# Weighted sums of edge groups in three graph convolutions: the running total is added by an identity product on PE, not by an addition on DVE

## The chip, the cores and the metric

One Trainium2 chip, and the kernel runs on one of its cores. The metric is the device time of one execution in microseconds. The engines are named as in the profile: PE (TensorE), DVE (VectorE), ACT (ScalarE), POOL (GpSimd) and SP (SyncE, which issues DMAs here).

## The reference

The program is a chain of ten graph layers on 3125 nodes and 100000 edges (src, dst), with a feature width of 64. The first three layers are transformer convolutions; they are the only ones that the change touches:

```python
kj = k[src] + e                        # e = eattr @ We, per edge
alpha = jnp.sum(q[dst] * kj, axis=-1) / jnp.sqrt(jnp.float32(C))
m = jax.ops.segment_max(alpha, dst, num_segments=n)
a = jnp.exp(alpha - m[dst])
s = jax.ops.segment_sum(a, dst, num_segments=n)
a = a / (s[dst] + 1e-16)
vj = v[src] + e
out = jax.ops.segment_sum(a[..., None] * vj, dst, num_segments=n)
```

The first two have two heads of 32 channels, the third one head of 64. Five graph attention layers, another one, and a layer of eight heads follow them; all of these are left as they are.

## The kernel before

`sort_edges` sorts the edges by their destination into groups. The nodes lie in 25 blocks of 128, one node per partition. A group holds 128 rows of up to G = 4 edges; all edges of a row have the same destination, and all rows of a group belong to one block. There are 240 groups per convolution, each block having a run of them. `attend_rows` (from line 949) goes through the groups once per convolution and keeps, for the block at hand, a running maximum per row of logits and the running sums of weighted values, 66 columns (two heads of 32 channels and a count) or 65 (one head). When the maximum rises, the old sums are scaled down by an exponential: the usual online softmax.

Five engines run one and the same loop over the groups, `pipeline`, as a hand-written software pipeline: body i does stage 0 of group i, stage 1 of group i-1, and so on, and `on(k)` says whether stage k has a group. The loop is unrolled by RING = 4, the number of slots of most buffers, and jumps back once in four groups. The order of the work on an engine is that of its body; between engines every step waits on a counting semaphore, and `past(g, n)` leaves a wait out for the first n groups.

What the engines do in one body, in their order:

- DVE (`@block.vector`): the one-hot matrix hot16 of destinations (L1223), snap, the running counts of edges (L1231, for group i-3), offers with the group's maximum (L1239, i-2), pairs (L1248), run_max (L1255), prod (L1262), ex_in (L1270), raw (L1275), the weighted values wval (L1279, i-3), source(0), logit, source(1), top, source(2) (L1215, L1289, L1293, i-1), then the addition of the running sums at L1302 (i-3), and diff (L1308, i-2).
- PE (`@block.tensor`): cand, the transposes of top (L1119), queries and edge terms (L1127, L1128), the transposes of stage 0 (L1134, L1135), half of the counting products into ps_count (L1108), the maximum's product ps_max (L1144), the other half, and the sum: G fp32 products of hot with wval into ps_sum (L1154, i-3). PE waits for diff of the group before ahead of cand.
- ACT (`@block.scalar`): turned, away and hot (L1169, L1171, L1175), old, which is the sums of the group before times ex (L1183, i-3, one instruction per head), the two distances and the Relu that make the last one-hot columns (L1189, L1191, L1196), and the exponentials ex and wval's last column (L1201, L1205, i-2).
- POOL: four indirect gathers per group (L1087), three groups ahead.
- SP: the loads of records, and seven bodies behind, the stores of sums (L1067) and of the counts snap (L1072).

The buffer sums has four slots; group g writes slot g mod 4 and reads that of g-1 through old. The tile old and the PSUM tile ps_sum exist once. Semaphores around the change: summed (PE's sum of a group is done), scaled (old is there, once per head), merged (sums of a group are in their slot), sums_kept (a store of sums has landed), weighted (wval is there). `wait_apart` waits on a semaphore by an instruction of its own that also counts up a semaphore that nobody reads.

Of the kernel before, what the change touches and what calls it, by code (L numbers as in the profile page):

```python
# [23 lines left out]
ALU = mybir.AluOpType  # L24
ACT = mybir.ActivationFunctionType
# [11 lines left out]
G = 4  # L37
RING = 4
# [19 lines left out]
def wait_apart(eng, sem, value, carrier):  # L58

    eng.wait_ge(sem, value)  # L60
    eng.sem_inc(carrier, 1)
# [12 lines left out]
def past(i, n):  # L74

    return not isinstance(i, int) or i >= n
# [872 lines left out]
def attend_rows(nc, st, sh, table, q_table, held_sums, records, graph, got_in, calls, w_edge, totals, third):  # L949
# [10 lines left out]
    H, C, VW, ROW, AW = sh.heads, sh.c, sh.vw, sh.row, sh.aw  # L960
# [7 lines left out]
    with ExitStack() as ctx:  # L968
        def sb(name, shape, dt=F32):
            return ctx.enter_context(nc.sbuf_tensor(f"{name}_{nc.next_id()}", shape, dt))  # L970
# [28 lines left out]
        old = sb("old", [P, VW])  # L999
        sums = sb("sums", [P, RING, VW])  # L1000
# [6 lines left out]
        ps_sum = psum("ps_sum", [P, 512])  # L1007
# [7 lines left out]
        with phase(nc, *names) as (block, sems):  # L1015
            s = dict(zip(names, sems))
# [86 lines left out]
            def _(pe):  # L1103
# [8 lines left out]
                def body(i, slot, on):  # L1112
                    if on(2):
                        g = i - 2
# [6 lines left out]
                    if on(1):  # L1121
                        g, sl = i - 1, (slot - 1) % RING
                        pe.wait_ge(s["turned_ready"], g + 1)
                        if past(g, 2):
# [4 lines left out]
                                  stop=True).then_inc(s["q_ready"], 1)  # L1129
# [6 lines left out]
                    if on(2):  # L1136
                        g, sl = i - 2, (slot - 2) % RING
# [9 lines left out]
                    if on(3):  # L1147
                        g, sl = i - 3, (slot - 3) % RING
                        pe.wait_ge(s["hot_ready"], g + 1)
                        pe.wait_ge(s["weighted"], g + 1)  # L1150
                        if past(g, 1):
                            pe.wait_ge(s["merged"], g)
                        for t in range(G):
                            m = pe.matmul(ps_sum[:, 0:VW], hot[:, sl, :], wval[:, sl % 2, t, :, :].rearrange("p h c -> p (h c)"),  # L1154
                                          start=t == 0, stop=t == G - 1)
                        m.then_inc(s["summed"], 1)

                pipeline(pe, body)

            @block.scalar  # L1160
            def _(act):
                act.wait_ge(s["start"], 6)

                def body(i, slot, on):
                    if on(0):
                        act.wait_ge(s["turns_ready"], i + 1)
                        if past(i, RING):
                            act.wait_ge(s["maxed"], i - (RING - 1))
                        act.activation(turned[:, slot, :, :], ps_turn[:, 0:2 * P].rearrange("p (k e) -> p k e", k=2),  # L1169
                                       ACT.Identity).then_inc(s["turned_ready"], 1)  # L1170
                        act.activation(away[:, slot, :], ps_turn[:, 0:P], ACT.Identity, scale=-BIG,  # L1171
                                       bias=st.big[:, 0:1]).then_inc(s["away_ready"], 1)
                        if past(i, RING):
                            act.wait_ge(s["summed"], i - (RING - 1))
                        act.activation(hot[:, slot, :], hot16[:, slot, :], ACT.Identity).then_inc(s["hot_ready"], 1)  # L1175
                    if on(3):
                        g, sl = i - 3, (slot - 3) % RING
                        if past(g, 1):
                            act.wait_ge(s["merged"], g)
                        act.wait_ge(s["ex_ready"], g + 1)  # L1180
                        for h in range(H):
                            cols = slice(h * AW, (h + 1) * AW)
                            act.activation(old[:, cols], sums[:, (sl - 1) % RING, cols], ACT.Identity,  # L1183
                                           scale=ex[:, sl % 2, h:h + 1]).then_inc(s["scaled"], 1)
                    if on(1):
                        g, sl = i - 1, (slot - 1) % RING
# [11 lines left out]
                    if on(2):  # L1198
                        g = i - 2
# [10 lines left out]
            def _(dve):  # L1210
                def body(i, slot, on):
                    three, two, one = (slot - 3) % RING, (slot - 2) % RING, (slot - 1) % RING
# [12 lines left out]
                    if on(3):  # L1225
                        g = i - 3
# [7 lines left out]
                    if on(2):  # L1234
                        g = i - 2
# [6 lines left out]
                    if on(1):  # L1242
                        g, par = i - 1, one % 2
# [7 lines left out]
                    if on(2):  # L1251
                        g, par, was = i - 2, two % 2, (two + 1) % 2
# [4 lines left out]
                    if on(1):  # L1257
                        g = i - 1
# [5 lines left out]
                    if on(2):  # L1264
                        g, par, was = i - 2, two % 2, (two + 1) % 2
# [6 lines left out]
                    if on(1):  # L1272
                        g, par = i - 1, one % 2
                        dve.wait_ge(s["prod_ready"], g + 1)
                        dve.tensor_reduce(raw[:, par, :, :], by_head(prod[:, :, :]), AX.X, ALU.add).then_inc(s["raw_ready"], 1)  # L1275
                    if on(3):
                        g = i - 3
# [3 lines left out]
                    if on(1):  # L1281
                        g, par = i - 1, one % 2
# [10 lines left out]
                        dve.tensor_reduce(top[:, par, :], logit[:, par, :, :].rearrange("p g h -> p h g"), AX.X,  # L1293
                                          ALU.max).then_inc(s["top_ready"], 1)
                        source(2, width - half).then_inc(s["src_ready"], 1)
                    if on(3):
                        g = i - 3
                        if past(g, RING):
                            dve.wait_ge(s["sums_kept"], 16 * g - 16 * (RING - 1))
                        dve.wait_ge(s["summed"], g + 1)  # L1300
                        dve.wait_ge(s["scaled"], H * (g + 1))
                        dve.tensor_tensor(sums[:, three, :], ps_sum[:, 0:VW], old[:, :], ALU.add).then_inc(s["merged"], 1)  # L1302
                    if on(2):
                        g = i - 2
                        dve.wait_ge(s["maxed"], g + 1)
# [586 lines left out]
```

## Time and profile before

| | |
|---|---|
| median of 3 runs | 9316.98 us (9311.03 to 9320.52) |
| the profiled execution | 9331.5 us, its span 9329.7 us |
| PE busy in the span | 6574.4 us, 70% |
| DVE busy | 7626.3 us, 82% |
| ACT busy | 4875.6 us, 52% |
| POOL busy | 6336.9 us, 68% |
| granted TensorE clock, mean | 0.882 of full speed |

The profile is of one execution. Its page gives busy times, the span in 40 slices of some 233 us, the costliest groups of instructions and the waits ahead of them. A share of the span is a mean over stages with different limits, so each stage is read for itself: the convolutions are the slices 6 to 25. The releaser that stands behind an idle time is inferred from semaphores; where the engine named had long been done, it was another. Rows of one engine overlap slightly, since an instruction starts while the one ahead of it writes its last results, and a short wait can hide in such an overlap without being listed as idle.

### The profile page before, as it was taken

What the parts mean: (1) busy time and instruction counts of PE and PEld (TensorE: products, weight loads), DVE (VectorE), ACT (ScalarE), POOL (GpSimd) and SP (SyncE); (2) the same over time, 40 slices, a digit from 0 to 9 for tenths busy, and PEclk for the clock granted to TensorE, in tenths of its full rate; (3) what the DMA queues carried; (4) which work ended last, traced back from release to release, by engine and by line L of the source; (5) the groups of instructions that cost most, each with busy time, mean ns of one, the idle gap of its engine ahead of it and who ended that gap; (6) DMA issues with size and microseconds to landing.
All of it is one profiled execution on the core that took longest, in us unless ns stands there. A gap on an engine that the chain in (4) does not pass through costs nothing. (4 is left out here: it accounts for less than half of the span.)

```text
span 9329.7 us, 168664 instructions
## 1 busy us (share of the span) xinstructions
PE 6574.4 (70%) x34746; PEld 4298.3 (46%) x34746; DVE 7626.3 (82%) x21823; ACT 4875.6 (52%) x10033; POOL 6336.9 (68%) x5363
## 2 busy tenths in 40 slices
PE   3776648888868888877888874264564464799996
PEld 2554425555444555545555553231221122477775
DVE  8776649999959999967999975588898888777775
ACT  0221128888848888856888873232232232355452
POOL 1777767666637767645666655866888878577774
PEclk9999999999969999978999996686786787788886
DMA  3111126666776666685666786764555545333334
GB/s 110 26 25 26 25 64 166 165 165 164 159 104 156 168 165 167 166 117 142 180 182 182 180 145 162 254 239 165 194 195 188 188 156 209 95 69 69 68 70 41
DMA packets 1667479, 1285.30 MB, mean 138 GB/s; under 512 B 1400290, under 2 KB 1470002, under 8 KB 1642690
## 3 DMA queue, kind: packets, MB, share of 16 engines
q1 hardware_dynamic: 1454630, 1005.15, 35.5%
q0 software_dynamic: 171168, 267.28, 17.3%
q10 hardware_dynamic: 41468, 10.42, 0.5%
q8 instruction: 86, 1.41, 0.1%
q14 instruction: 127, 1.04, 0.0%
HBM read 746.97 MB, written 535.24 MB: 137 GB/s over the span
## 5 line engine op out<-in xcount | busy, mean ns | idle before, releaser
L1087 POOL DMA_INDIRECT got<-table_conv,rec x2880 | 2777.5, 964 | 1387.5 <-issue 1132.1
L1401 POOL DMA_INDIRECT edges_by_src<-held_meta,held_place x782 | 1799.3, 2301 | 526.7 <-DMA held_place<-held_slots 290.2
L1108 PE MATMUL ps_count<-hot_src,hot 128*128 128x500 f16 (+1 forms) x6720 | 1625.5, 373 | 360.2 <-DVE snap L1231 327.7
L1196 ACT ACTIVATE hot_src<-distance,ones 128x1500 f16<-128x1500 f32 (+1 forms) x720 | 1172.9, 1629 | 24.6
L329 POOL DMA_INDIRECT edges_by_dst<-send,slots x782 | 858.2, 1097 | 424.9 <-issue 237.8
L716 POOL DMA_INDIRECT got<-table_heads,rec x880 | 860.8, 978 | 327.6 <-issue 233.0
L1108 PEld LDWEIGHTS ps_count<-hot_src,hot 128*128 128x128 f16 x6720 | 638.7, 109 | 879.6 <-issue 549.2
L1518 PE MATMUL ps_dense<-dense_tiles,table_nodes 128*65 128x512 f32 (+1 forms) x2100 | 849.3, 557 | 252.2 <-DVE dense_tiles L1644 252.2
L1231 DVE TENSOR_TENSOR snap<-snap,ps_count 128x1000 f32<-128x1000 f32 (+1 forms) x720 | 910.7, 1265 | 113.6 <-DMA edge_totals<-snap 110.0
L1215 DVE TENSOR_SCALAR hot_src<-column,rec 128x1000 f16<-128x1000 f16 (+3 forms) x2160 | 1002.7, 470 | 0.0
L1189 ACT ACTIVATE distance<-column,rec 128x1000 f32<-128x1000 f16 (+1 forms) x720 | 847.3, 1177 | 0.0
L1154 PEld LDWEIGHTS ps_sum<-wval,hot 128*128 128x128 f32 x5760 | 736.1, 196 | 228.1 <-issue 211.2
L1154 PE MATMUL ps_sum<-wval,hot 128*128 128x66 f32 (+1 forms) x5760 | 780.4, 280 | 12.7 <-DVE wval L1279 6.1
L1551 ACT ACTIVATE dense_tiles<-dense_tiles,al 128x3200 f32<-128x3200 f32 x150 | 444.3, 2962 | 592.4 <-DVE dense_tiles L1631 592.4
L380 ACT ACTIVATE lo_t<-ps_lo 128x128 f32<-128x128 f32 x782 | 216.6, 277 | 900.9 <-PE ps_lo L359 900.9
L366 PE MATMUL ps_look<-taken,lo_t 128*128 128x25 f32 x1564 | 464.5, 385 | 282.9 <-issue 282.9
L1518 PEld LDWEIGHTS ps_dense<-dense_tiles,table_nodes 128*65 128x65 f32 x2100 | 280.8, 139 | 820.7 <-issue 610.4
L366 PEld LDWEIGHTS ps_look<-taken,lo_t 128*128 128x128 f32 x1564 | 392.1, 311 | 501.0 <-issue 500.6
L1169 ACT ACTIVATE turned<-ps_turn 128x256 f32<-128x256 f32 x720 | 276.1, 383 | 614.3 <-PE ps_turn L1135 609.7
L1119 PE MATMUL ps_top<-ident,top 128*128 128x128 f32 x1200 | 273.9, 294 | 405.6 <-DVE diff L1308 373.8
L1631 DVE SCALAR_TENSOR_TENSOR dense_tiles<-dense_tiles,al 128x3200 f32<-128x3200 f32 x150 | 530.8, 3542 | 7.6 <-PE ps_dense L1518 7.4
L1191 ACT ACTIVATE distance<-column,rec 128x500 f32<-128x500 f16 (+1 forms) x720 | 526.3, 731 | 0.0
(278 smaller groups left out, 15234.8 us busy)
## 6 DMA issues: line engine op xcount, KB each, us to landing
edge_totals<-snap SPq DMA_DIRECT2D x480, 500.0 KB
dense_tiles<-edge_counts SPq DMA_DIRECT2D x150, 1600.0 KB
edge_totals<-snap SPq DMA_DIRECT2D x240, 600.0 KB
dense_tiles<-edges_absent SPq DMA_DIRECT2D x125, 800.0 KB
attr<-edges_by_dst SPq DMA_DIRECT2D x720, 64.0 KB
got<-table_conv,rec POOLq DMA_INDIRECT x2880
edge_counts<-dense_tiles SPq DMA_DIRECT2D x25, 1600.0 KB
dense_tiles<-edge_totals SPq DMA_DIRECT2D x12, 3200.0 KB, 17.1
```

Of the source, the lines that this page charges most:

```text
L329: pool.indirect_dma_start(records_dst, bass.IndirectOffsetOnAxis(ap=slots[0][0:part, at:at + 1], axis=0), send[0:part, n % 3, c, :], None) ...
L366: pe.matmul(ps_look[:, (c - 1) % 2, 0:NB], lo_t[:, (c - 1) % 2, :], taken[:, (c - 1) % 2, :], start=True, stop=True).then_inc(looked, 1)
L716: pool.indirect_dma_start(got[:, slot, t, :], None, table, bass.IndirectOffsetOnAxis(ap=rec[:, slot, t, 0:1].bitcast(I32), axis=0),).then_ ...
L1087: pool.indirect_dma_start(got[:, slot, t, :], None, table, bass.IndirectOffsetOnAxis(ap=rec[:, slot, t, 0:1].bitcast(I32), axis=0),).then_ ...
L1108: m = pe.matmul(ps_count[:, n, 0:size], hot16[:, sl, :], hot_src[:, sl % 2, t, at:at + size], start=t == 0, stop=t == G - 1)
L1154: m = pe.matmul(ps_sum[:, 0:VW], hot[:, sl, :], wval[:, sl % 2, t, :, :].rearrange("p h c -> p (h c)"), start=t == 0, stop=t == G - 1)
L1189: act.activation(distance[:, half:half + width], column[:, :], ACT.Square, scale=-1.0, bias=rec[:, sl, G - 1, 3:4]).then_inc(s["distance_r ...
L1196: act.activation(hot_src[:, sl % 2, G - 2:G, :].rearrange("p t s -> p (t s)")[:, width - half:2 * width], distance[:, :], ACT.Relu, scale= ...
L1215: return dve.tensor_scalar(hot_src[:, one % 2, t, 0:upto], column[:, 0:upto], rec[:, one, t, 3:4], None, ALU.is_equal)
L1231: dve.tensor_tensor(snap[:, three, :].rearrange("p (n c) -> p n c", n=banks), snap[:, (three - 1) % RING, :].rearrange("p (n c) -> p n c", ...
L1401: pool.indirect_dma_start(self.table, bass.IndirectOffsetOnAxis(ap=self.place[0:part, c:c + 1], axis=0), self.meta[0:part, c, :], None).th ...
L1518: m = pe.matmul(dn.ps[0:D + 1, c, 0:n], st.table[:, b, 0:D + 1], dn.pair[:, b % SLOTS, 512 * c:512 * c + n], start=b == 0, stop=b == NB - 1)
```

## The change

The running total is no longer added on DVE. PE starts the sum of a group with one more product, identity times old, and lets the G products accumulate on it, so that ps_sum holds the finished sums. ACT copies them to their slot of sums, in the next body, ahead of old. In detail:

- PE waits for scaled, which DVE did before, and issues the product of st.ident with old.
- ACT gets stage 4: it waits for sums_kept (through `wait_apart`) and summed, copies ps_sum to sums and counts up merged. Ahead of old it also waits for summed of the group before, since now PE reads old.
- DVE loses the addition and the three waits ahead of it.

```diff
@@ -1150,9 +1150,11 @@
                         pe.wait_ge(s["weighted"], g + 1)
                         if past(g, 1):
                             pe.wait_ge(s["merged"], g)
+                        pe.wait_ge(s["scaled"], H * (g + 1))
+                        pe.matmul(ps_sum[:, 0:VW], st.ident[:, :], old[:, :], start=True, stop=False)
                         for t in range(G):
                             m = pe.matmul(ps_sum[:, 0:VW], hot[:, sl, :], wval[:, sl % 2, t, :, :].rearrange("p h c -> p (h c)"),
-                                          start=t == 0, stop=t == G - 1)
+                                          start=False, stop=t == G - 1)
                         m.then_inc(s["summed"], 1)
 
                 pipeline(pe, body)
@@ -1173,9 +1175,16 @@
                         if past(i, RING):
                             act.wait_ge(s["summed"], i - (RING - 1))
                         act.activation(hot[:, slot, :], hot16[:, slot, :], ACT.Identity).then_inc(s["hot_ready"], 1)
+                    if past(i, 4):
+                        g = i - 4
+                        if past(g, RING):
+                            wait_apart(act, s["sums_kept"], 16 * g - 16 * (RING - 1), s["carrier"])
+                        act.wait_ge(s["summed"], g + 1)
+                        act.activation(sums[:, slot, :], ps_sum[:, 0:VW], ACT.Identity).then_inc(s["merged"], 1)
                     if on(3):
                         g, sl = i - 3, (slot - 3) % RING
                         if past(g, 1):
+                            act.wait_ge(s["summed"], g)
                             act.wait_ge(s["merged"], g)
                         act.wait_ge(s["ex_ready"], g + 1)
                         for h in range(H):
@@ -1293,13 +1302,6 @@
                         dve.tensor_reduce(top[:, par, :], logit[:, par, :, :].rearrange("p g h -> p h g"), AX.X,
                                           ALU.max).then_inc(s["top_ready"], 1)
                         source(2, width - half).then_inc(s["src_ready"], 1)
-                    if on(3):
-                        g = i - 3
-                        if past(g, RING):
-                            dve.wait_ge(s["sums_kept"], 16 * g - 16 * (RING - 1))
-                        dve.wait_ge(s["summed"], g + 1)
-                        dve.wait_ge(s["scaled"], H * (g + 1))
-                        dve.tensor_tensor(sums[:, three, :], ps_sum[:, 0:VW], old[:, :], ALU.add).then_inc(s["merged"], 1)
                     if on(2):
                         g = i - 2
                         dve.wait_ge(s["maxed"], g + 1)
```

## Rows read from the trace of the kernel before

**Rows 1.** The line L1302: durations, first and last start, idle time by cause.
```profile
L1302 DVE TENSOR_TENSOR sums<-ps_sum,old x720: 203/226/229, 1356.8 to 5680.6; 128x66 f32<-128x66 f32 x120, 128x65 f32<-128x65 f32 x60
...
  DMA sums_conv<-sums: 60.3, 78
```

**Rows 2.** The page: busy times of the engines, and DVE's busy tenths by slice.
```profile
PE 6574.4 (70%) x34746; PEld 4298.3 (46%) x34746; DVE 7626.3 (82%) x21823; ACT 4875.6 (52%) x10033; POOL 6336.9 (68%) x5363
...
DVE  8776649999959999967999975588898888777775
```

**Rows 3.** Stretches: length, busy us per engine with instructions, PE clock, DMA share, GB/s.
```profile
1400.00:2500.00 1100.00, 914.13 (x5157) 552.65 (x5158) 1038.25 (x3770) 921.90 (x1984) 767.17 (x796) 1.00 0.65 165
2560.00:2740.00 180.00, 127.78 (x557) 80.96 (x557) 116.28 (x409) 99.96 (x213) 73.27 (x76) 0.72 0.92 113
4300.00:5450.00 1150.00, 941.33 (x5951) 666.29 (x5952) 1098.60 (x3489) 1012.49 (x1849) 794.94 (x825) 0.98 0.69 182
```

**Rows 4.** Groups of instructions, 1400 to 2500 us: count, busy us, mean ns, idle before.
```profile
L1087 POOL DMA_INDIRECT got<-table_conv,rec x796 | 767.9, 965 | 332.9 <-issue 276.3 <-DMA attr<-edges_by_dst 56.3 <-DVE pairs L1248 0.3
...
L1169 ACT ACTIVATE turned<-ps_turn 128x256 f32<-128x256 f32 x199 | 76.3, 383 | 158.8 <-PE ps_turn L1135 158.8
```

**Rows 5.** Groups of instructions, third convolution, 4300 to 5450 us.
```profile
L1169 ACT ACTIVATE turned<-ps_turn 128x256 f32<-128x256 f32 x205 | 78.6, 383 | 117.0 <-PE ps_turn L1135 113.3 <-issue 3.7
...
L1205 ACT ACTIVATE wval<-diff 128x4 f32<-128x4 f32 x205 | 39.7, 194 | 13.8 <-DVE diff L1308 13.8
```

**Rows 6.** DVE in order of time: ordinary group, behind the jump, third convolution.
```profile
3208.20 0.34 DVE L1215 TENSOR_SCALAR hot_src<-column,rec 128x500 f16<-128x500 f16 x1
3208.62 0.23 DVE L1302 TENSOR_TENSOR sums<-ps_sum,old 128x66 f32<-128x66 f32 x1
3208.76 0.15 DVE L1308 TENSOR_TENSOR diff<-logit,ps_top 128x8 f32<-128x8 f32 x1
3208.96 0.25 DVE L1223 TENSOR_SCALAR hot<-iota,rec 128x128 f16<-128x128 f16 x1
3209.17 1.20 DVE L1231 TENSOR_TENSOR snap<-snap,ps_count 128x1000 f32<-128x1000 f32 x1
...
3219.37 0.34 DVE L1215 TENSOR_SCALAR hot_src<-column,rec 128x500 f16<-128x500 f16 x1
3219.99 0.23 DVE L1302 TENSOR_TENSOR sums<-ps_sum,old 128x66 f32<-128x66 f32 x1 [0.29 <-PE ps_sum L1154]
3220.14 0.15 DVE L1308 TENSOR_TENSOR diff<-logit,ps_top 128x8 f32<-128x8 f32 x1
...
4899.40 0.37 DVE L1215 TENSOR_SCALAR hot_src<-column,rec 128x600 f16<-128x600 f16 x1
4899.81 0.23 DVE L1302 TENSOR_TENSOR sums<-ps_sum,old 128x65 f32<-128x65 f32 x1
4899.95 0.15 DVE L1308 TENSOR_TENSOR diff<-logit,ps_top 128x4 f32<-128x4 f32 x1
```

**Rows 7.** PE in order of time: ps_max, the sum, and the next cand.
```profile
3206.28 0.38 PE L1144 MATMUL ps_top<-run_max,turned 128*128 128x2 f32 x2
...
3207.45 1.08 PE L1154 MATMUL ps_sum<-wval,hot 128*128 128x66 f32 x8
...
3209.06 0.40 PE L1119 MATMUL ps_top<-ident,top 128*128 128x128 f32 x2 [0.54 <-DVE diff L1308]
```

**Rows 8.** ACT in order of time, the same groups.
```profile
3204.14 0.19 ACT L1201 ACTIVATE ex<-ex_in 128x2 f32<-128x2 f32 x1
...
3205.36 0.36 ACT L1171 ACTIVATE away<-ps_turn,big 128x128 f32<-128x128 f32 x1
...
3205.61 0.31 ACT L1175 ACTIVATE hot<-hot 128x128 f32<-128x128 f16 x1
3205.81 0.53 ACT L1183 ACTIVATE old<-sums,ex 128x33 f32<-128x33 f32 x2
...
3207.26 0.70 ACT L1191 ACTIVATE distance<-column,rec 128x500 f32<-128x500 f16 x1
...
3207.99 1.55 ACT L1196 ACTIVATE hot_src<-distance,ones 128x1500 f16<-128x1500 f32 x1
```

## The prediction

> **What bounds the kernel now.** I read the page first, for the whole, then one line's instructions for where the changed step runs, then the stretches, then the time-ordered rows of single groups, since shares of busy time can't tell which engine a pipeline of five waits for.
>
> The changed step is the addition at L1302, once per group, 720 times between 1356.8 and 5680.6 us [rows 1]: three convolutions of 240 groups. Outside this stretch nothing of the change runs. DVE's slices stand at 9 nearly throughout it [rows 2]. Two kinds of stretches have to be kept apart [rows 3]. In 1400 to 2500 us (first convolution; the second looks the same) DVE is busy 1038 of 1100 us, ACT 922, PE 914, POOL 767, and 199 groups pass [rows 4]: 5.53 us each. In 4300 to 5450 us (third, one head, 1200 columns) DVE is busy 1099 of 1150 us and ACT 1012, with 205 groups [rows 5]: 5.61 us each. But in 2560 to 2740 us, the tail of the first convolution, DVE is busy only 116 of 180 us while the DMA share is 0.92: there transfers bound, and so they do in the tails of the two others. I count some 30 groups per convolution as tail and 210 as steady, 630 in all. The steady ones are DVE's.
>
> Now one steady group on DVE [rows 6]: source(2) starts at 3208.20, the addition at 3208.62, diff at 3208.76, the next group's hot at 3208.96. A DVE row may start some 0.08 before the one ahead of it ends: diff starts 0.14 after the addition, which takes 0.23. So behind source(2), of 0.34, the next instruction could start at 3208.46. The addition starts 0.16 later. Its cause stands on PE [rows 7]: the eight rows of the sum start at 3207.45 and take 1.08, to 3208.53, and the addition starts 0.09 behind them. DVE waits for PE in nearly every group, in a piece too short to be listed as idle. Once in four groups, behind the loop's jump, it is longer: source(2) at 3219.37, addition at 3219.99, diff at 3220.14 [rows 6].
>
> **What the removal gives.** In the first two convolutions source(2) to diff is 0.56 in an ordinary group and 0.77 in the one of four behind the jump. Without the addition diff can start 0.26 behind source(2), since its own wait, for maxed, belongs to products that PE ended before its sum (3206.28 + 0.38 against 3207.45 [rows 7]). The saving is 3 x 0.30 + 0.51 = 1.41 per four groups, 0.35 a group; 0.14 of it is the addition's own slot and the rest is the wait. In the third, source(2) to diff is 0.55 [rows 6], and the slot of a 0.37 instruction is 0.29: 0.26 in this group, about 0.3 with a longer one behind the jump. DVE also loses the wait for the stores of sums (60.3 us in 78 groups [rows 1]), most of it in the tails, where it is no gain: ACT inherits it, and the stores wait for the same transfers.
>
> **What is late next.** Each engine must be able to follow a period that is 0.35 shorter.
> PE gets one fp32 product of 66 columns. The sum is 8 rows in 1.08 us, where the last one's latency is counted too; a single product is two rows and at most 1.08 x 2 / 8 = 0.27. PE idles 0.54 ahead of the next cand product, for diff [rows 7]. diff would come 0.3 earlier and PE's sum end 0.27 later, so that idle shrinks to about 0 and no wait is made: 0 on the path. The next user on DVE, offers, needs cand only behind snap, whose 1.20 us cover it [rows 6]. If that cover were gone the cost would be the whole 0.27 x 630 = 170 us. The product also waits for scaled. ACT's old ends at 3205.81 + 0.53 = 3206.34 and PE's sum begins at 3207.45 [rows 7, 8]: 1.11 of margin, 0.78 of it left after ACT's own addition below.
> ACT gets a copy of 66 columns out of PSUM, whose price no row has. The nearest: ex, 2 columns, 0.19; hot, 128 columns, 0.31; away, 128 columns of PSUM, 0.36 [rows 8]. I take 0.30, about the middle of 0.19 and 0.36 and on away's side because the source is PSUM. Ordinary rows of ACT overlap (hot starts 0.25 behind away of 0.36), but old must wait for the copy's own semaphore, as the Relu does for the second distance (3207.26 + 0.70, then 3207.99: 0.03). So the copy costs its full length and 0.03: 0.33 a group, between 0.2 and 0.45. ACT idles 158.8 us in 199 groups [rows 4], 0.80 each: after 0.33 some 0.47 remain, over the 0.35 needed. In the third convolution it idles 113.3 us in 205 groups [rows 5], 0.55 each, and 0.07 ahead of wval; 0.29 remain, and ACT and DVE are level. ACT's wait for summed replaces one for merged, which came later, so nothing queued behind it (old, both distances, the Relu) starts later than by those 0.33; SP's stores of sums run four groups behind and have more than a body of slack.
> For the length of the copy the Trainium skill ("ScalarE: Activation LUTs", section "What ACT_TABLE_LOAD costs") has a figure: 186 ns and 0.833 ns per element with immediate scale and bias. The rows of 2 and 128 columns agree; by it the copy would be an estimated 0.24 and ACT's share 0.27 instead of 0.33, which changes the third convolution alone, by about 0.05 x 210 = 10 us.
> POOL issues 796 gathers in the 199 groups, each 0.965 busy and 0.30 issue: 1007 of 1100 us, so 93 us, 0.47 a group, are to be had [rows 4]. That too is over 0.35, but not by much.
>
> **The sum.** First and second convolution 420 x 0.35 = 147 us, third 210 x 0.28 = 59 us: 206 us if the period follows DVE exactly. It won't: ACT, POOL and PE come within 0.1 to 0.2 us of DVE's new period, and engines so level lend each other their irregular groups. I take 0.30 and 0.22: 126 + 46 = 172 us. The tails give 0. The profiled execution took 9331.5 us (its span of 9329.7 and 1.8 around it), 14.5 above the median of the runs: 9331.5 - 172 = 9159.5, less 14.5 is 9145.
>
> **The rivals.**
> (a) Only the slot: DVE's place is freed, but another party holds it (ACT at the dear end of 0.45, with 0.35 left of 0.80 and 0.17 of 0.62, or the level engines of above losing more). Then the gain is about the addition's own slot, 0.14 x 630 to 720 = 88 to 101 us: 9216 to 9229. For it speaks that four engines are within 0.2; against it, that the wait for PE's sum leaves DVE's queue altogether.
> (b) More: with nothing to wait for, hot follows diff by 0.1 rather than 0.2, and DVE saves 0.45 a group in the first two and ACT lets 0.35 pass in the third: 189 + 74 = 263 us, 9054. The levels of ACT and POOL (0.47) speak against it.
> (c) POOL or the loads of records hold the pace: a record's load waits for ACT's Relu, which comes 0.33 later in the body, and POOL waited 56.3 us for such loads [rows 4]. Where the gathers come as late as before, nothing is gained: 9317 within 20. Against it: the waits of DVE for gathers don't appear among those of its rows here.
> (d) Slower: ACT binds. ps_sum is one bank, so the next sum can't start before ACT has copied the last one, and the identity product stands at the head of PE's sum and waits for old, behind the copy. It decides from the point where copy and waits add more than ACT's idle 0.80 (0.62 in the third). At 1.0 each group gets longer by 0.2 to 0.4: 420 x 0.2 + 210 x 0.38 = 164 us, 9480. Only a copy of three times the nearest row would do this.
> On the last: the Trainium skill's "PSUM — Partial Sum Buffer" (section "PSUM bank collisions raise a hardware error") asks that reads and writes of one bank be held apart by semaphores. The trace agrees in that each sum's rows begin behind the addition that reads the bank; by the rule the single bank makes PE and ACT take turns, and the time would be that of (d) if the copy came late.
> That the addition stays in some other form on DVE can't be: the diff takes it out and adds nothing there.
>
> **How the numbers follow.** Forecast 0.60; (a) 0.17; (b) 0.08; (c) 0.08; (d) 0.07. Faster by over 0.2% (19 us, about what a measurement of this kernel can tell from no change): forecast, (a) and (b), 0.85; within, 0.08; slower, 0.07. The range takes in the forecast with ACT's bounds and (a) above, and half of (b) below: 9085 to 9235. Left out are (c), (d) and part of (b), just under 0.2.
>
> **What would show it.** After: L1302 gone; L1154 with 10 rows a group instead of 8 and a sum of 1.3 us; a new ACT row sums<-ps_sum of 0.24 to 0.36; source(2) to diff 0.26 and 0.29; PE's idle ahead of cand near 0; ACT's idle ahead of turned falling from 0.80 to about 0.15 a group; groups of 5.2 us in the stretch of the first convolution and 5.4 in the third; tails as long as before. Wrong it would be if ACT's turned no longer waited for PE at all in the first two (then ACT binds), if gathers appeared ahead of pairs, or if the tails moved.

## The result, and the profile after

The changed kernel takes 9065.49 us (9064.34 to 9082.97) against 9318.75 us before, a ratio of 0.9734 with a 95% interval of 0.9721 to 0.9746; on a second chip 9086.81 against 9331.98, 0.9736 (0.9719 to 0.9752). It is faster by 253 us, where 172 were forecast, and it lies below the stated range.

The spans of the two profiled executions are 9329.7 and 9062.5 us, 267.2 apart. I take the times of the 240 diff rows of each convolution and measure between them, from the 9th to the 206th group ("steady") and from there to the last ("tail"):

| convolution | steady before, us | after | tail before | after |
|---|---|---|---|---|
| first | 1091.8 | 998.4 | 251.6 | 247.2 |
| second | 1084.8 | 999.9 | 254.0 | 244.6 |
| third | 1105.0 | 1038.7 | 258.2 | 256.8 |

So 244.6 of the 267.2 us are in the steady groups and 15 in the tails. The median distance from one diff to the next, by its place in the loop of four:

| | ordinary | behind the jump |
|---|---|---|
| first convolution, before | 5.30, 5.30, 5.32 | 6.18 |
| first, after | 4.99, 4.98, 4.99 | 5.01 |
| third, before | 5.36, 5.36, 5.40 | 5.95 |
| third, after | 5.07, 5.07, 5.00 | 5.22 |

The stretches of the kernel after, in the columns of [rows 3]: first convolution, its tail, third convolution.

```profile
1400.00:2350.00 950.00, 900.95 (x5255) 562.33 (x5254) 936.61 (x3376) 907.51 (x2060) 711.62 (x753) 0.99 0.71 180
2420.00:2600.00 180.00, 134.71 (x636) 88.83 (x635) 115.08 (x414) 114.11 (x256) 88.21 (x93) 0.75 0.94 113
4200.00:5200.00 1000.00, 901.58 (x5875) 639.87 (x5873) 962.36 (x3033) 956.52 (x1896) 728.00 (x758) 0.99 0.74 193
```

PE, DVE and ACT are now all busy for 95 to 99% of the first stretch. The tail is what it was in [rows 3]: 115 us of DVE in 180 and a DMA share above 0.9.

DVE in order of time in the kernel after, first across the jump of the loop (it lies between diff and hot), then at an ordinary place; [rows 6] answers to it.

```profile
1799.31 0.34 DVE L1224 TENSOR_SCALAR hot_src<-column,rec 128x500 f16<-128x500 f16 x1
1799.56 0.15 DVE L1310 TENSOR_TENSOR diff<-logit,ps_top 128x8 f32<-128x8 f32 x1
1799.69 0.26 DVE L1232 TENSOR_SCALAR hot<-iota,rec 128x128 f16<-128x128 f16 x1
1799.96 1.20 DVE L1240 TENSOR_TENSOR snap<-snap,ps_count 128x1000 f32<-128x1000 f32 x1
...
1804.31 0.34 DVE L1224 TENSOR_SCALAR hot_src<-column,rec 128x500 f16<-128x500 f16 x1
1804.57 0.15 DVE L1310 TENSOR_TENSOR diff<-logit,ps_top 128x8 f32<-128x8 f32 x1
1804.64 0.24 DVE L1232 TENSOR_SCALAR hot<-iota,rec 128x128 f16<-128x128 f16 x1
1804.80 1.18 DVE L1240 TENSOR_TENSOR snap<-snap,ps_count 128x1000 f32<-128x1000 f32 x1
```

source(2) to diff is 0.26 as forecast. But hot, too, now follows closer behind diff: by 0.07, where it was 0.20, and across the jump by 0.13, where it was 0.75 (medians of the first convolution, as all medians by place below). This stands in the next rows too. The group of hot and its waits in the first convolution, of the kernel before (1400 to 2500 us):

```profile
L1223 DVE TENSOR_SCALAR hot<-iota,rec 128x128 f16<-128x128 f16 x199 | 56.0, 282 | 36.1 <-issue 29.5
...
DVE hot L1223 <- issue: 29.5, 50, 0.7
```

and of the kernel after (1400 to 2350 us):

```profile
L1087 POOL DMA_INDIRECT got<-table_conv,rec x753 | 713.0, 947 | 238.7 <-issue 230.5 <-DMA attr<-edges_by_dst 7.9 <-DVE pairs L1257 0.3
...
L1171 ACT ACTIVATE turned<-ps_turn 128x256 f32<-128x256 f32 x187 | 71.4, 382 | 15.7 <-PE ps_turn L1135 9.2 <-issue 3.7
...
L1232 DVE TENSOR_SCALAR hot<-iota,rec 128x128 f16<-128x128 f16 x188 | 46.3, 246 | 0.1
...
L1183 ACT ACTIVATE sums<-ps_sum 128x66 f32<-128x66 f32 x187 | 42.1, 225 | 0.0
```

DVE's idle time ahead of hot was 36.1 us in 199 groups, 29.5 of them in 50 waits at the jumps, 0.6 each. It has become 0.1. ACT's idle ahead of turned fell from 0.80 to 0.08 a group. The copy takes 225 ns. And POOL, at 0.947 busy and 0.30 issue per gather, fills 939 of the 950 us.

**What the 5.30 us of the kernel before were.** Not DVE's own work, but a closed chain through two engines. DVE's diff stood behind PE's sum, and PE's counting products wait until DVE's snap has read ps_count. PE in the kernel before, the group that follows [rows 7]:

```profile
3210.51 1.01 PE L1108 MATMUL ps_count<-hot_src,hot 128*128 128x500 f16 x4
3211.57 0.38 PE L1144 MATMUL ps_top<-run_max,turned 128*128 128x2 f32 x2
3211.82 1.01 PE L1108 MATMUL ps_count<-hot_src,hot 128*128 128x500 f16 x4
3212.74 1.08 PE L1154 MATMUL ps_sum<-wval,hot 128*128 128x66 f32 x8
```

The sum ahead of these ends at 3208.53. diff starts at 3208.76, hot at 3208.96, snap runs from 3209.17 to 3210.37 [rows 6], the counts start 0.14 later, and the next sum ends at 3213.82: 5.29 us. The medians of the ordinary groups add up to the same: 0.24 from the sum's end to diff, 0.20 to hot, 0.21 to snap, 1.20 for snap, 0.15 to the counts, 1.06 to ps_max, 1.17 to the sum and 1.08 for it, 5.31. Behind the jump four of these steps are longer, by 0.55 (diff to hot), 0.06 (hot to snap), 0.14 (ps_max to the sum) and 0.10 (sum to diff). Any time that DVE stood idle at the jump thus lengthened the group. In the kernel after, the sum ends 0.23 behind the start of diff, and the chain is open.

**What the 4.99 us of the kernel after are.** At an ordinary place source(2) to diff fell by 0.30, diff to hot by 0.13 and hot to snap by 0.05, 0.48 together, but the group by only 0.31. The difference is in source(0) and source(1), whose instructions, of the same shape as before, take longer. DVE and POOL in order of time:

```profile
1807.60 0.94 POOL L1087 DMA_INDIRECT got<-table_conv,rec  x1 [0.30 <-issue]
1808.18 0.61 DVE L1224 TENSOR_SCALAR hot_src<-column,rec 128x1000 f16<-128x1000 f16 x1
1808.78 0.52 DVE L1224 TENSOR_SCALAR hot_src<-column,rec 128x1000 f16<-128x1000 f16 x1
1808.85 0.94 POOL L1087 DMA_INDIRECT got<-table_conv,rec  x1 [0.30 <-issue]
```

They took 0.47 each before and take 0.61 and 0.52 (medians), 0.19 together. How long one takes goes with where it falls beside POOL's gathers: in the first stretch the 135 that start 0.55 to 0.70 us behind the start of a gather take 0.61 in the median, the 153 that start in the last 0.15 us ahead of the next gather 0.52, and the 35 that start in a gather's first 0.5 us 0.47; in the kernel before, those that start 0.55 to 0.70 us behind a gather take 0.62 as well, but they are 29. POOL meanwhile starts its gathers 1.25 us apart, within 0.01, 705 of 751 times. So DVE, which without this lengthening would need 4.80 a group, is slowed beside POOL's gathers, and the two run in step at four gathers a group. Behind the jump, where diff to snap is 0.17 longer, both instructions take 0.47, which is how the jump hides in 5.01.

### The profile page after: what moved, and what is told of

It is laid out like the page before. It is cut to its first block and busy times, and to the rows that moved or that the text cites. A ratio compares the mean times of both kernels' runs of the same rounds, so it can differ in the third digit from the quotient of the medians.

```text
span 9062.5 us, 173003 instructions
## 1 busy us (share of the span) xinstructions
PE 6680.3 (74%) x36186; PEld 4414.0 (49%) x36186; DVE 7447.9 (82%) x21103; ACT 4997.8 (55%) x10753; POOL 6323.1 (70%) x5363
## 5 line engine op out<-in xcount | busy, mean ns | idle before, releaser
L1087 POOL DMA_INDIRECT got<-table_conv,rec x2880 | 2745.3, 953 | 1162.4 <-issue 1043.5
L1224 DVE TENSOR_SCALAR hot_src<-column,rec 128x1000 f16<-128x1000 f16 (+3 forms) x2160 | 1036.8, 486 | 0.0
L1257 DVE TENSOR_TENSOR pairs<-got,ps_q 128x512 f32<-128x512 f32 x720 | 489.1, 679 | 65.6 <-DMA got<-table_conv,rec 58.9
L1646 DVE SCALAR_TENSOR_TENSOR dense_tiles<-dense_tiles 128x3200 f32<-128x3200 f32 x150 | 522.0, 3483 | 0.9
```

The lines of the kernel that those rows point to most:

```text
L1087: pool.indirect_dma_start(got[:, slot, t, :], None, table, bass.IndirectOffsetOnAxis(ap=rec[:, slot, t, 0:1].bitcast(I32), axis=0),).then_ ...
L1224: return dve.tensor_scalar(hot_src[:, one % 2, t, 0:upto], column[:, 0:upto], rec[:, one, t, 3:4], None, ALU.is_equal)
```

## The experiments

The theories. A: DVE lost the time in its wait for PE's sum. J, a part of it: while it waits, DVE's queue doesn't get through the loop's jump, so the jump's time comes on top of each fourth group. B, the rival of A: the addition's own slot and DVE's lighter load. Of what sets the new 4.99 us: C, ACT; D, POOL's gathers, 16 of them in four groups.

**The changed kernel again**, unchanged, on the chip of the next three.

> The changed kernel once more, as the yardstick for the other runs on this chip: 9065 us by every theory. Its period of four groups in the first convolution is 19.98 us, before it was 22.09.

9086.81 us, ratio 0.9736. Its steady groups in the first convolution: 5.00 us, and 20.01 for four.

**The wait alone.**

```diff
                         source(2, width - half).then_inc(s["src_ready"], 1)
+                    if on(3):
+                        wait_apart(dve, s["summed"], i - 3 + 1, s["carrier"])
                     if on(2):
```

> The changed kernel, with one thing put back: at the place of the old addition DVE waits for PE's sum (summed), and adds nothing. Theory A (the time was lost in that wait: it kept DVE's queue from going on to diff, and through the loop's jump, before PE's sum was done): the wait brings nearly all of it back, and more by PE's sum, which has the identity product on top (0.22 us); ordinary groups 5.2 to 5.4 us, the one behind the jump again some 0.8 longer, 9280 to 9340 us. Theory B (the time went with the addition's own slot on DVE and with what DVE does less): the wait costs what it exceeds DVE's own end, under 0.1 us a group, 9065 to 9120 us.

9548.35 us, ratio 1.0232 (1.0215 to 1.0249): the wait costs 462 us against the changed kernel and makes it slower than the kernel before. Ordinary groups of the first convolution take 5.67 us and those behind the jump 6.40; in the third it is 5.61 and 7.59, and why the jump costs so much there is left open. A holds and B falls; the size was missed on the dear side. DVE in this kernel, in order of time:

```profile
1801.97 0.40 DVE L1224 TENSOR_SCALAR hot_src<-column,rec 128x500 f16<-128x500 f16 x1
1802.67 0.16 DVE L1312 TENSOR_TENSOR diff<-logit,ps_top 128x8 f32<-128x8 f32 x1 [0.30 <-PE ps_sum L1156]
1803.34 0.25 DVE L1232 TENSOR_SCALAR hot<-iota,rec 128x128 f16<-128x128 f16 x1 [0.51 <-issue]
```

and PE:

```profile
1801.12 0.43 PE L1154 MATMUL ps_sum<-old,ident 128*128 128x66 f32 x2
1801.38 1.06 PE L1156 MATMUL ps_sum<-wval,hot 128*128 128x66 f32 x8
```

The sum ends at 1802.44 and diff starts 0.23 later, just what the kernel before had from the sum's end to diff (3208.53 to 3208.76, [rows 6, 7]). The chain is closed again, and now it holds PE's new product. Of the 0.37 by which an ordinary group is longer than before, 0.24 is the sum, from 1.08 to 1.32 with the product, 0.10 stands between ps_max and the sum, and 0.04 between diff and hot. Where DVE waits for the sum, the product on PE is paid in full. And the idle of 0.51 ahead of hot is back at the jump.

**A wait that is over.** The same instruction at the same place, for the sum of the group before.

```diff
                         source(2, width - half).then_inc(s["src_ready"], 1)
+                    if on(3):
+                        if past(i - 3, 1):
+                            wait_apart(dve, s["summed"], i - 3, s["carrier"])
                     if on(2):
```

> Control for the kernel with the wait alone: the same wait instruction at the same place, but for PE's sum of the group before, which was done a group earlier. If it is the time in which DVE's queue is held that costs, this costs nothing: 4.99 and 5.0 us a group in the first two convolutions, within 0.2% of the changed kernel. If the instruction itself costs, by its slot on DVE or by ending the run of queued instructions ahead of the jump, groups behind the jump get longer by 0.3 to 0.7 us, 9110 to 9190 us.

9085.83 us (one run), before at 9331.39 on this chip: ratio 0.974, nothing lost. Groups of the first convolution: 4.99, 4.96, 4.99 and 5.07 behind the jump (5.18 in the second, where the changed kernel has 5.03). The instruction by itself costs at most this 0.06 to 0.15 at a jump; the rest is the time in which the queue is held.

**The addition moved only.** The kernel before, its addition taken from the end of the body to the next one, behind snap and ahead of offers; PE and ACT untouched.

```diff
+                    if past(i, 4):
+                        g = i - 4
...
+                        dve.wait_ge(s["summed"], g + 1)
+                        dve.wait_ge(s["scaled"], H * (g + 1))
+                        dve.tensor_tensor(sums[:, slot, :], ps_sum[:, 0:VW], old[:, :], ALU.add).then_inc(s["merged"], 1)
                     if on(2):
                         g = i - 2
...
-                    if on(3):
-                        g = i - 3
...
-                        dve.wait_ge(s["summed"], g + 1)
-                        dve.wait_ge(s["scaled"], H * (g + 1))
-                        dve.tensor_tensor(sums[:, three, :], ps_sum[:, 0:VW], old[:, :], ALU.add).then_inc(s["merged"], 1)
```

> The kernel before, with DVE's addition only moved: from the end of the body to the next body, behind snap. No identity product, no copy on ACT. Theory A: PE's sum is long done there, so nothing waits; only the slot of 0.14 us stays on DVE, and if something else than DVE sets the 4.99 us of the changed kernel, not even that shows: 9040 to 9110 us, third convolution at or below that of the changed kernel, since ACT has no copy. Theory B: the addition still costs DVE what it did, 9220 to 9317 us.

9089.44 us, ratio 0.9739 (0.9722 to 0.9755), as fast as the changed kernel. So neither the identity product nor ACT's copy was needed for the gain. Groups of the first convolution: 5.06 and 5.24 behind the jump, of the third 5.13 and 5.18. Its rows in the first convolution, 1400 to 2350 us:

```profile
L1223 DVE TENSOR_SCALAR hot<-iota,rec 128x128 f16<-128x128 f16 x184 | 44.7, 243 | 0.1
...
L1240 DVE TENSOR_TENSOR sums<-ps_sum,old 128x66 f32<-128x66 f32 x185 | 39.7, 215 | 0.0
```

The addition is there, nothing is idle ahead of it, and hot doesn't wait behind the jump. With the slot of 0.14 (0.23 less the overlap) DVE's period is 5.06; without it, 4.92. Even that is not DVE's work alone: here source(2) takes 0.47 instead of 0.34 in most groups, those in which it starts 0.6 to 0.8 us behind a gather, and 4.80 + 0.13 + 0.14 gives the 5.06 within 0.01. What a jump costs can be read here, where POOL doesn't cover it: 0.18, 5.24 less 5.06.

**ACT's copy made twice**, the first into a spare tile.

```diff
+                        act.activation(spare[:, :], ps_sum[:, 0:VW], ACT.Identity)
                         act.activation(sums[:, slot, :], ps_sum[:, 0:VW], ACT.Identity).then_inc(s["merged"], 1)
```

> The changed kernel with the copy made twice on ACT, the first one into a spare tile. Theory C (ACT sets the 4.99 us a group): every group longer by the second copy's slot, 0.13 to 0.2 us, 9150 to 9200 us. Theory D (POOL's gathers set it: 16 of them in a loop of four groups at 1.25 us, 19.98 us): first and second convolution keep 4.99 as far as ACT has slack, only the third grows, 9065 to 9110 us.

9104.0 us (one run), 17 over the changed kernel on that chip. The first convolution stays at 4.99 (997.8 us for its steady groups), the third goes from 1049.4 to 1061.2 us. The second copy moves old from 0.51 to 0.62 behind hot. ACT has time for these 0.12 in the first two and not in the third. C falls for the first two.

**ACT lighter.** ACT leaves out its second distance instruction, and what it would write stays a constant.

```diff
-                        act.activation(distance[:, 0:half], column[:, width - half:width], ACT.Square, scale=-1.0,
-                                       bias=rec[:, sl, G - 2, 3:4]).then_inc(s["distance_ready"], 1)
```

> The changed kernel without ACT's second distance instruction (0.70 us of ACT a group in the first two convolutions, 0.79 in the third); the half it would write holds a constant, so the counts of edges are wrong. Theory D: first and second convolution stay at 4.99 a group; the third, where ACT's copy and its wider instructions make it the last engine, falls from 5.3 to about 5.0 a group: 9020 to 9060 us. Theory C (ACT sets 4.99): all three fall, by 0.07 or more in the first two.

9032.2 us (one run), before at 9314.99. The first two convolutions don't move (998.0 and 1003.2 us of steady groups) though ACT is 109 us less busy in the same stretch of the first; the third falls from 1038.7 (the changed kernel's first profile) to 1004.9 us, and its groups that take over 0.3 us more than the median of their place from 30 to 10. So in the third ACT is last, and in the first two it isn't. The first stretch in this kernel:

```profile
1400.00:2350.00 950.00, 901.66 (x5254) 562.32 (x5254) 937.38 (x3374) 798.32 (x1873) 713.78 (x752) 1.00 0.70 180
```

**Three gathers instead of four.** The fourth edge's features stay zero, and the waits for gathers count three.

```diff
-                    for t in range(G):
+                    for t in range(3):
                         pool.indirect_dma_start(
```

> The changed kernel, but in the convolutions POOL gathers only three of the four edges of a row; the fourth one's features stay zero, so the result is another. Theory D (POOL's 16 gathers set the 19.98 us of four groups): POOL's own floor falls to 15 us, and the period goes down to that of DVE, which the kernel with the late addition shows as 5.06 less that addition's slot of 0.14, 4.92 us a group: 0.07 a group on 400 groups, some 30 us, 9040 to 9065 us on this chip's scale; the tails, which are bound by transfers, may add as much again. Theory C' (another engine sets 4.99): the steady groups stay at 4.99.

8879.72 us, ratio 0.9535 (0.9521 to 0.9550), 188 us below 0.9734 of that chip's 9315. Most of it is in the tails, which take 204.5, 205.0 and 216.3 us instead of 247.2, 244.6 and 256.8: 123 us, where I had expected some 30. The steady groups of all three take 56 us less. Ordinary ones of the first convolution take 4.94 instead of 4.99 and four in a row 19.78 instead of 19.98. In the second they take 4.94 to 4.99, but 5.23 behind the jump, and four take 20.02 against 19.99. What the second gains, 13.5 us, is in its irregular groups: those that took over 0.3 us more than the median of their place, 11 and 10 in the first two, are 1 and 1. The same stretch, groups of instructions:

```profile
L1087 POOL DMA_INDIRECT got<-table_conv,rec x578 | 568.5, 984 | 383.3 <-issue 285.9 <-DMA attr<-edges_by_dst 78.8 <-DVE pairs L1257 18.6
```

D holds as far as it reaches. With POOL idle for 1.25 us a group DVE no longer runs in step with it, in the first convolution the period comes down to 4.94, and no further, for some of DVE's hot_src still fall beside a gather. POOL is last there by 0.05 us a group; in the second that can't be told. The run also moves a quarter fewer gathered rows, so it doesn't separate POOL's own time from the transfers; that POOL starts its gathers 1.25 us apart in about nine cases of ten or more, in every kernel with 4.99, speaks for POOL.

**The identity product twice** on PE.

```diff
+                        pe.matmul(ps_sum[:, 0:VW], st.ident[:, :], old[:, :], start=True, stop=True)
                         pe.matmul(ps_sum[:, 0:VW], st.ident[:, :], old[:, :], start=True, stop=False)
```

> The changed kernel with the identity product made twice on PE; the second one starts the sum anew, so the result is the same. It adds 0.22 us a group on PE. If PE's product lies beside other work, as the forecast had it (PE with idle time left), the time stays within 0.2% of the changed kernel's, 9070 to 9105 us. If the first product has used PE's idle ahead of cand up, each group gets longer by up to 0.2 us: 9150 to 9220 us.

9065.97 us (one run), before at 9314.99: ratio 0.973, nothing lost, steady groups at 4.99. Even 0.22 us more of PE a group are covered once DVE doesn't wait for the sum.

**Loops of eight**, in the kernel before and in the changed one, on all engines but POOL.

```diff
-                with eng.Fori(2, groups // RING) as j:
-                    for k in range(RING):
-                        body(RING * j + k, k, lambda k: True)
+                with eng.Fori(1, groups // (2 * RING)) as j:
+                    for k in range(2 * RING):
+                        body(2 * RING * j + k, k % RING, lambda k: True)
```

> The kernel before with loops of eight groups instead of four between jumps, on all engines but POOL. Theory J (behind each jump the kernel before loses 0.87 us, since DVE can't go through the jump before PE's sum is done): half of the jumps are gone, 80 of them in all, and 80 x 0.87 = 70 us with them: about 9250 us if before is at 9320, with every eighth group at 6.2 us. If a longer loop brings fetches of its own, part of it is lost.

9473.99 us, ratio 1.0158 (1.0142 to 1.0173): slower, against the expectation, and yet J's part is to be seen. In the second convolution seven groups of eight take 5.3 us and one 6.07; its steady stretch falls from 1084.8 to 1064.2 us, 20.6 us for 24 or 25 jumps saved, 0.84 each. The third goes from 1105.0 to 1092.0. But the first one takes 1258.1 us: one group of eight there takes 13.76 us. Waits in its stretch, 1400 to 2500 us (us in total, times, the longest):

```profile
DVE hot L1223 <- issue: 142.7, 21, 9.0
```

and the page's queues of instructions, of this kernel

```profile
q14 instruction: 274, 2.24, 0.1%
```

and of the kernel before

```profile
q14 instruction: 127, 1.04, 0.0%
```

DVE stands some 7 us at every jump of this one convolution with nothing to wait for that the profile shows, and twice as many instruction packets are moved. The Trainium skill ("Advanced Engine Details and Errata", section "ISA Cache") puts the instruction cache of an engine other than TensorE at two lines of 256 instructions; a loop that lies across one more line than fits could fetch like this in one convolution and not in the others. Where the lines fall no run here shows, so that part is argued and not shown.

> The changed kernel with loops of eight groups. Theory J: the jump costs nothing there any more (5.01 against 4.99 us), so there is nothing to win: within 0.3% of the changed kernel's 9065 to 9087 us. If jumps still cost it as they cost the kernel before, it gains as much, some 70 us.

9091.37 us (one run), before at 9331.39: ratio 0.974, the same as with loops of four. In the first convolution 5.02 behind the jump, 5.00 else; in the third 5.62 behind it, where it was 5.22, so that half the jumps save nothing there. The jump costs the changed kernel nothing that a longer loop gave back.

**Each where it is better**: the changed form in the two convolutions with two heads, the late addition in the third, where ACT is last.

```diff
+    on_act = sh.heads == 2
...
-                        pe.wait_ge(s["scaled"], H * (g + 1))
-                        pe.matmul(ps_sum[:, 0:VW], st.ident[:, :], old[:, :], start=True, stop=False)
+                        if on_act:
+                            pe.wait_ge(s["scaled"], H * (g + 1))
+                            pe.matmul(ps_sum[:, 0:VW], st.ident[:, :], old[:, :], start=True, stop=False)
...
-                    if past(i, 4):
+                    if on_act and past(i, 4):
```

and on DVE, where `on_act` is false, the addition of the kernel with the late addition.

> The better half of each: first and second convolution as in the changed kernel (identity product on PE, copy on ACT), the third with DVE's late addition, where ACT is the last engine and has no time for a copy. On this chip the third convolution took 1355.6 us from first to last group with the copy and 1327.5 with the late addition: 28 us less than the changed kernel, 9050 to 9070 us if the changed one is at 9087.

9044.21 us, ratio 0.9712 (0.9699 to 0.9725).

> The kernel with the identity product in the first two convolutions and DVE's late addition in the third, once more, for its ratio: 0.971 of the kernel before, as against 0.9735 of the changed kernel.

9070.62 us on the third chip, ratio 0.9716 (0.9703 to 0.9729). Twice it comes out 0.2% below the changed kernel's 0.9734 and 0.9736, with intervals that just overlap, so the gain is likely and not shown by the times alone. The profiles agree with it: the third convolution has 1020.3 and 1025.8 us of steady groups, against 1038.7 and 1049.4 in the changed kernel. It has the lowest ratio of those that compute all.

## Why the prediction was right and wrong

**The hidden wait: right. What it was part of: not seen.** DVE waited for PE's sum at the end of each body, and source(2) to diff became 0.26; the wait alone, put back, costs 0.68 us an ordinary group. But the forecast took the pace for DVE's own, and it was the chain of sum, diff, hot, snap and counts, 5.30, where DVE with its addition needs 5.06 once the chain is open (the late addition). Ordinary groups of the first two convolutions were to save 0.30 in the sum and saved 0.31 to 0.34, and that they agree so well is luck. Two terms are missing from the 0.30 and nearly cancel: hot and snap came 0.18 sooner behind diff, and hot_src, slowed beside POOL's gathers, took 0.19 more.

**The jump: the step that failed.** The step was "3 x 0.30 + 0.51" for four groups: behind the jump it counts only what stood between source(2) and diff. That group saved 1.17 (6.18 to 5.01) in the first convolution and 1.04 (6.08 to 5.03) in the second. The 0.66 and 0.53 more are time at the jump, most of it the idle ahead of hot, 0.6 and 0.5, which went with the wait. The forecast had put this idle at nothing, as a fixed cost of the loop, and gave no reason; it lay on the chain. That it belongs to the held queue is shown by the wait alone, where it is back, by the wait that is over, the late addition and the loops of eight. That DVE then works through the jump while its last instructions still run is what these runs suggest; no row shows it directly. Over 52 jumps in each convolution it is 62 us. By the medians of the four places, a loop of four went from 22.10 to 19.98 in the first, from 22.01 to 19.99 in the second and from 22.08 to 20.37 in the third: 2.12, 2.02 and 1.71 saved, where the sum had 1.41, 1.41 and 1.12. Over 210 groups that is 69 us more in the first two and 31 in the third, where the group behind the jump saved 0.73 and the others 0.29 to 0.40.

**The discount on level engines: right in size.** "I take 0.30 and 0.22" took 34 us off 206. What the steady groups take over the medians of their places did grow: from 3.5 to 14.4 us in the first convolution, from 1.1 to 15.5 in the second and from 17.9 to 35.7 in the third, 43 us in 197 groups each and some 46 in 210. In the first two it isn't PE or ACT that lends: with 0.12 added on ACT or 0.22 on PE this excess stays between 13.7 and 18.3 us, and with three gathers it is gone. It goes for the most part with gathers that come late. DVE's waits for them in the first stretch, of which the kernel before has none:

```profile
DVE pairs L1257 <- DMA got<-table_conv,rec: 8.7, 7, 2.1
```

In the third it goes with ACT, as the lighter ACT shows, with 13.7 us. So the 172 + 69 + 31, less 12 for the dearer discount, are 260, and the steady groups show 244.6 in 197, which is 261 in 210. The rest of the 267 in the spans is in the first groups and the tails.

**The floor of POOL: right as a number, not drawn upon.** 0.47 a group to be had from POOL was the tightest bound on the first two convolutions, and the first took 93.4 us / 197 = 0.47 of it. [rows 4] give it as 16 x (0.965 + 0.30) = 20.2 us for four groups, irregular ones counted in; the ordinary four groups of the kernel after stand at 19.98, 16 times 1.25.

**ACT: right, with its terms off.** The copy took 0.225 instead of 0.30. By the Trainium skill ("ScalarE: Activation LUTs", section "What ACT_TABLE_LOAD costs") it was an estimated 0.24, which the trace meets within 0.02. And old starts 0.08 behind the copy's end instead of 0.03. Copy start to old start is 0.31 (1806.94 to 1807.25), behind hot's 0.20 as ever: ACT's addition is the 0.33 of the forecast within 0.03. The ACT rows in order of time:

```profile
1806.74 0.31 ACT L1177 ACTIVATE hot<-hot 128x128 f32<-128x128 f16 x1
1806.94 0.23 ACT L1183 ACTIVATE sums<-ps_sum 128x66 f32<-128x66 f32 x1
1807.25 0.54 ACT L1192 ACTIVATE old<-sums,ex 128x33 f32<-128x33 f32 x2
```

That ACT would be last in the third convolution was right (the lighter ACT shows it), and that convolution gained 66 us in its 197 steady groups, against 59 in 210 before the discount and 46 after it.

**PE: right.** Its product costs nothing on the path, even doubled. That it would cost its whole length "if that cover were gone" is shown by the wait alone: the sum is 0.24 longer, and the group 0.37.

**The tails: nearly right.** They are 15 us shorter in all, where the forecast had 0. That is 15 of the 95 us by which the 267 in the spans exceed the 172.

**The rivals.** (b) came nearest: 9054, and its mechanism, hot closer behind diff, is in the rows, 0.07 instead of 0.20. But POOL took that back at the ordinary places, and the time came so near by the jump, which (b) lacked as well. I gave it 0.08 and let the range end half way to it. (a) and (d) didn't happen: the gain was far more than the slot, and ACT's copy kept clear of PE's sum. (c) didn't either as it was put, but one of the signs named for being wrong did appear: gathers ahead of pairs, 10.5 us in ten groups of the first convolution and 7.3 in nine of the second.

## What to carry to other kernels

Look in a software pipeline for an engine that waits at the end of its body for a product begun in the same body: the wait is hidden from the idle columns by the overlap of instructions, and it can close a chain through both engines, on which the time at the loop's jump then lies too. Follow that chain from one group to the next before saying which engine sets the pace. Moving the waiting step one body on may give all of the gain, as it did here, without new work for other engines; price the jump with the wait, since what looks like a fixed cost of a loop may belong to the wait in front of it. Then compute each other engine's own floor per loop from its rows (here 16 gathers at 1.25 us), take the highest of them, and keep a discount for the irregular groups. A sum that comes out right can hold two missed terms: look at the steps and not only at the period.

## What the runs showed of the hardware

- A jump of the loop costs DVE 0.5 to 0.6 us of idle time where its queue is held by a wait in front of it (29.5 us at 50 jumps), and no idle where it isn't (0.1 us in 188 groups). The group behind the jump then is still 0.18 longer in the kernel with the late addition.
- DVE's hot_src, 128x1000 fp16, takes 0.47 us, but 0.61 when it starts 0.55 to 0.70 us behind the start of a gather on POOL. In the kernel after, source(0) falls there in 38 of 49 groups at each ordinary place of the loop, and in none behind the jump.
- ACT copies 128x66 fp32 from PSUM to SBUF in 225 ns, as long as DVE takes for the addition of the same shape (226 ns).
- A loop of eight bodies made DVE stand about 7 us at each jump in one convolution of three (142.7 us in 21 waits), with nothing to wait for that the profile shows, and in the two others not; q14, the queue of instructions, moved 274 packets instead of 127.
- POOL starts one indirect gather every 1.25 us where nothing holds it, before (478 of 685 distances in 1400 to 2350 us) and after (705 of 751). That DVE can't run ahead of it in the first two convolutions because its hot_src instructions are lengthened beside the gathers fits all rows; why they are lengthened, no run here shows.
